# One recurrence over both 256-column blocks of a unit, with the carried terms added beforehand

### What is the reference?

```python
# x: 4 x 1024 tokens, D = 256; E = 512 channels, N = 16 states, 8 experts, top 2
xn = layernorm(x)
x = x + mamba(xn) + moe(xn)

def mamba(resid):                                  # the change acts here
    ...
    delta = softplus(xc @ wd1.T @ wd2.T + wd2_b)   # (B, L, E)
    Bm, Cm = xc @ wB.T, xc @ wC.T                  # (B, L, N)
    # for every channel e and state n, over the L = 1024 tokens of a sequence:
    h[l] = exp(delta[l, e] * A[e, n]) * h[l - 1] + delta[l, e] * xc[l, e] * Bm[l, n]
    y[l, e] = sum over n of h[l] * Cm[l, n]
    ...

def moe(x):     # each token goes to two of eight experts: silu(x @ W1) * (x @ V1) @ W2
    ...
```

### Which lines change?

The two scans of a unit become one over 512 columns that starts from zero. Column 0 of every decay buffer is set to zero once and is no longer written, so the scan starts afresh at each of the two blocks. What a carried state adds to the first column is made beforehand for all 16 states of a chunk and pair of blocks: ScalarE computes the first column's decays into `head`, GpSimd multiplies them by the carried states, and VectorE adds one unit's two numbers into the first columns of `bps` ahead of its scan. The inputs are now made two units ahead, right before the scan of the unit between; the last columns are kept after the scan has been issued, not ahead of it. Several waits are asked once for two units or only for a stage's first piece, or stand in another order, and `whole` shares the memory of `idx`.

```diff
+IN_SLOTS = 2
...
+def lead_steps(r):
+
+    return sum(k // 2 % CPB > 0 for k in range(r + 1))
+
+
+def led(w):
+
+    return sum(k // (2 * N) % CPB > 0 for k in range(w + 1))
...
             # ScalarE
-                at_least(act, s_scan, 2 * (w - EXP_SLOTS) + 2)
+                at_least(act, s_scan, w - EXP_SLOTS + 1)
                 for i in range(2):
                     e = 2 * q + i
-                    nc.scalar.activation(aexp[:, w % EXP_SLOTS, i, :], delta[:, c % 2, e, :], ACT.Exp,
+                    nc.scalar.activation(aexp[:, w % EXP_SLOTS, i, 1:CH], delta[:, c % 2, e, 1:CH], ACT.Exp,
                                          scale=Am[:, e, n:n + 1]).then_inc(s_a, 1)
+            def first_decays(w):
 
                 c, q, n = unit(w)
                 if q == 0:
+                    act.wait_ge(dlt, c + 1)
+                if c % CPB > 0:
+                    at_least(act, s_lead, lead_steps(w // N - 1))
+                    for i in range(2):
+                        e = 2 * q + i
+                        nc.scalar.activation(head[:, q, :, i], Am[:, e, :], ACT.Exp, scale=delta[:, c % 2, e, 0:1]).then_inc(s_a0, 1)
...
             for w in range(UNITS):
+                if (w + 2) % N == 0 and w + 2 < UNITS:
+                    first_decays(w + 2)
                 if w + EXP_AHEAD < UNITS:
                     exps(w + EXP_AHEAD)
...
             # GpSimd
+            nc.gpsimd.memset(aexp[:, :, :, 0:1], 0.0).then_inc(rows_start, 1)
...
+            def carried_heads(w):
+
+                c, q, n = unit(w)
+                if c % CPB > 0:
+                    pool.wait_ge(s_a0, 2 * lead_steps(w // N))
+                    pool.wait_ge(s_cc, carry_copies(w - 2 * N + N - 1))
+                    nc.gpsimd.tensor_tensor(head[:, q, :, :], head[:, q, :, :], carry[:, q, :, :], ALU.mult).then_inc(s_lead, 1)
...
             for w in range(UNITS):
+                if (w + 2) % N == 0 and w + 2 < UNITS:
+                    carried_heads(w + 2)
                 if w >= PART_LAG and w % 2 == 0:
                     parts((w - PART_LAG) // 2)
...
             # VectorE
+            def lead(w):
+
+                c, q, n = unit(w)
+                if c % CPB > 0:
+                    dve.wait_ge(s_b, w + 1)
+                    if n == 0:
+                        dve.wait_ge(s_lead, lead_steps(w // N))
+                    b = bps[w % IN_SLOTS][:, :, 0]
+                    v.tensor_tensor(b, b, head[:, q, n, :], ALU.add).then_inc(s_in, 1)
+
             def products(w):
 
-                dve.wait_ge(uu, w // N + 1)
-                dve.wait_ge(ld_bc[w // 2 % ROW_PAIRS], 16 * (w // 2 // ROW_PAIRS + 1))
-                at_least(dve, s_scan, 2 * (w - 2) + 2)
-                v.tensor_tensor(bps[w % 2][:, :, :], ups[:, :, :],
+                if w % 2 == 0:
+                    dve.wait_ge(ld_bc[w // 2 % ROW_PAIRS], 16 * (w // 2 // ROW_PAIRS + 1))
+                    at_least(dve, s_cc, carry_copies(w - STATE_SLOTS))
+                    if w % N == 0:
+                        dve.wait_ge(uu, w // N + 1)
+                at_least(dve, s_scan, w - IN_SLOTS + 1)
+                v.tensor_tensor(bps[w % IN_SLOTS][:, :, :], ups[:, :, :],
                                 bcr[:, w % (2 * ROW_PAIRS), 0:CH].unsqueeze(1).to_broadcast([P, 2, CH]), ALU.mult).then_inc(s_b, 1)
...
-            def scan(w, i):
+            def scan(w):
                 c, q, n = unit(w)
-                if i == 0:
+                dve.wait_ge(s_a, 2 * w + 2)
+                if c % CPB > 0:
+                    dve.wait_ge(s_in, led(w))
+                else:
                     dve.wait_ge(s_b, w + 1)
+                if w % 2 == 0:
                     at_least(dve, s_part, (w - STATE_SLOTS) // 2 + 1)
-                    at_least(dve, s_cc, carry_copies(w - STATE_SLOTS))
-                    if c % CPB > 0:
-                        dve.wait_ge(s_cc, carry_copies(w - 2 * N))
-                dve.wait_ge(s_a, 2 * w + i + 1)
-                first = 0.0 if c % CPB == 0 else carry[:, q, n, i:i + 1]
-                v.tensor_tensor_scan(hb[:, w % STATE_SLOTS, i, :], aexp[:, w % EXP_SLOTS, i, :], bps[w % 2][:, i, :],
-                                     first, ALU.mult, ALU.add).then_inc(s_scan, 1)
+                if w == 0:
+                    dve.wait_ge(rows_start, 1)
+                v.tensor_tensor_scan(hb[:, w % STATE_SLOTS].rearrange("p i t -> p (i t)"), aexp[:, w % EXP_SLOTS].rearrange("p i t -> p (i t)"),
+                                     bps[w % IN_SLOTS][:, :, :].rearrange("p i t -> p (i t)"), 0.0, ALU.mult, ALU.add).then_inc(s_scan, 1)
...
             scale_by_delta(0)
             products(0)
+            products(1)
             at = places_of("DVE")
             for w in range(UNITS):
+                scan(w)
                 if w % 2 == 1 and w >= 3:
                     keep_carry(w - 3)
-                scan(w, 0)
-                if (w + 1) % N == 0 and w + 1 < UNITS:
-                    scale_by_delta(w + 1)
-                if w + 1 < UNITS:
-                    products(w + 1)
-                scan(w, 1)
                 for piece in at[w]:
                     do(piece)
+                if (w + 2) % N == 0 and w + 2 < UNITS:
+                    scale_by_delta(w + 2)
+                if w + 1 < UNITS:
+                    lead(w + 1)
+                if w + 2 < UNITS:
+                    products(w + 2)
```

More of the change, by code:

```diff
@@ L208, in count_uses @@
     order = list(prologue())
-    for c in range(CHUNKS):
-        for place in pieces(c):
-            order += place
+    for place in places_of("PE"):
+        order += place
     order += epilogue()
@@ L275, in mamba_moe @@
         idx = sb("idx", [P, JT], I32)
-        whole = sb("whole", [P, TOPK * TT], I32)
         te = sb("te", [1, JT], I32)
+        whole = idx[:, 0:TOPK * TT]
         xch = sb("xch", [P, SUB, D])
@@ L289, in mamba_moe @@
         carry = sb("carry", [P, 2, N, 2])
+        head = sb("head", [P, 2, N, 2])
         aexp = sb("aexp", [P, EXP_SLOTS, 2, CH])
@@ L322, in mamba_moe @@
         ups = ctx.enter_context(nc.psum_tensor("ups", [P, 2, CH], F32))
-        bps = [ctx.enter_context(nc.psum_tensor(f"bps{i}", [P, 2, CH], F32)) for i in range(2)]
+        bps = [ctx.enter_context(nc.psum_tensor(f"bps{i}", [P, 2, CH], F32)) for i in range(IN_SLOTS)]
         yps = ctx.enter_context(nc.psum_tensor("yps", [P, SUB, 2 * P], F32))
@@ L338, in mamba_moe @@
         zero_set = sem("zero_set")
+        rows_start = sem("rows_start")
         xt_zero = sem("xt_zero")
@@ L374, in mamba_moe @@
         s_cc = sem("s_cc")
+        s_a0 = sem("s_a0")
+        s_lead = sem("s_lead")
+        s_in = sem("s_in")
         s_part = sem("s_part")
@@ L557, in exps @@
                     act.wait_ge(dlt, c + 1)
-                at_least(act, s_scan, 2 * (w - EXP_SLOTS) + 2)
+                at_least(act, s_scan, w - EXP_SLOTS + 1)
                 for i in range(2):
                     e = 2 * q + i
-                    nc.scalar.activation(aexp[:, w % EXP_SLOTS, i, :], delta[:, c % 2, e, :], ACT.Exp,
+                    nc.scalar.activation(aexp[:, w % EXP_SLOTS, i, 1:CH], delta[:, c % 2, e, 1:CH], ACT.Exp,
                                          scale=Am[:, e, n:n + 1]).then_inc(s_a, 1)
+            def first_decays(w):
+                c, q, n = unit(w)
+                if q == 0:
+                    act.wait_ge(dlt, c + 1)
[4 more added lines that the diff above has]
+                        nc.scalar.activation(head[:, q, :, i], Am[:, e, :], ACT.Exp, scale=delta[:, c % 2, e, 0:1]).then_inc(s_a0, 1)
             def fill_ups(w):
                 c, q, n = unit(w)
+                at_least(act, s_b, w)
                 if q == 0:
                     act.wait_ge(x2r, c + 1)
-                at_least(act, s_b, w)
                 nc.scalar.activation(ups[:, :, :], x2[:, c % 2, 2 * q:2 * q + 2, :], ACT.Copy).then_inc(xps, 1)
@@ L602, in do @@
                     b = "G" if q == 0 else "V"
-                    at_least(act, conv, KE * c)
                     if q == 0:
+                        at_least(act, conv, KE * c)
                         if c % CPB == 0:
@@ L611, in do @@
                         nc.scalar.activation(xin[:, :, 0:TAPS - 1], src, ACT.Copy).then_inc(halo, 1)
-                    act.wait_ge(halo, c + 1)
                     wait_full(act, b, piece)
+                    if q == 0:
+                        act.wait_ge(halo, c + 1)
                     nc.scalar.activation(xin[:, 2 * q:2 * q + 2, TAPS - 1:], bank[b][:, :].rearrange("p (k t) -> p k t", k=2),
@@ L619, in do @@
                     wait_taken(act, "G" if e < 2 else "V", ("B2", e // 2, c))
-                    at_least(act, brow_w, 32 * c)
+                    if e == 0:
+                        at_least(act, brow_w, 32 * c)
                     nc.scalar.activation(tap[:, 0, :], xin[:, e, 0:CH], ACT.Identity, bias=cb[:, e:e + 1], scale=cw[:, e, 0:1])
@@ L643, in do @@
```

(49 more changed lines are left out.)

### What did one profiled run look like?

The page is one execution under the profiler, slowest core; times in us unless marked ns, Lnnn a source line. Parts: engine busy times, 40 slices in busy tenths (PEclk is TensorE's granted clock), DMA queues, the critical chain, the costliest instruction groups (busy, mean ns, idle before and its releaser), DMA issues.

```text
span 1259.2 us, 20153 instructions
## 1 busy us (share of the span) xinstructions
PE 1067.6 (85%) x5406; PEld 798.1 (63%) x5406; DVE 1153.9 (92%) x2103; ACT 1035.5 (82%) x2223; POOL 1010.6 (80%) x626
## 2 busy tenths in 40 slices
PE   4378476488899989999999999899999999988866
PEld 3267375465666666676767676676766667666654
DVE  5986788789999899999999999999999999999995
ACT  4797398589898898889888898989889898988853
POOL 1498177668898989889898989889898898988764
PEclk8677697698999999999999999999999999999887
DMA  7476822744545454555545554555545455544545
GB/s 231 150 222 196 316 93 84 236 138 152 146 127 156 132 172 130 145 150 151 143 137 149 135 160 142 148 151 138 148 142 150 148 154 151 143 135 123 151 142 180
DMA packets 87119, 195.09 MB, mean 155 GB/s; under 512 B 11185, under 2 KB 47153, under 8 KB 86929
## 3 DMA queue, kind: packets, MB, share of 16 engines
q1 hardware_dynamic: 69008, 171.18, 41.6%
q0 software_dynamic: 17712, 22.55, 11.0%
q10 hardware_dynamic: 288, 0.07, 0.0%
HBM read 171.22 MB, written 26.48 MB: 157 GB/s over the span
## 4 chain that ended last, share of the span: by engine, by line
PE 33%; POOL 30%; issue 15%; ACT 13%; DVE 6%; DMA 2%; POOLq 0%; DVEq 0%; ACTq 0%; SPq 0%
POOL part L792 16%; PE yps L893 7%; PE bankH L1056 5%; PE bankX L1090 4%; ACT aexp L561 4%; POOL acc L854 4%; PE bankV L1080 4%; POOL tap L828 4%; PE bankG L933 3%; POOL scr L800 2%; PE bankV L933 2%; POOL x L830 2%; ACT L561 2%; DMA acc<-scr,idx 1%; ACT w L709 1%
## 5 line engine op out<-in xcount | busy, mean ns | idle before, releaser
L792 POOL TENSOR_TENSOR part<-hb,bcr 128x1024 f32<-128x1024 f32 x256 | 619.8, 2437 | 158.6 <-DVE hb L1193 125.8
L1193 DVE TENSOR_TENSOR_SCAN hb<-aexp,carry,bps 128x256 f32<-128x256 f32 x768 | 546.3, 736 | 17.5 <-ACT aexp L561 13.0
L561 ACT ACTIVATE aexp<-delta,Am 128x256 f32<-128x256 f32 x1024 | 443.3, 501 | 6.9 <-DVE hb L1193 4.1
L893 PE MATMUL yps<-idn,part 128*128 128x128 f32 x2048 | 295.3, 285 | 79.6 <-POOL part L792 63.0
L1172 DVE TENSOR_TENSOR bps<-ups,bcr 128x512 f32<-128x512 f32 x512 | 346.9, 678 | 4.5 <-DMA bcr<-brows 3.4
L893 PEld LDWEIGHTS yps<-idn,part 128*128 128x128 f32 x2048 | 247.4, 146 | 154.7 <-POOL part L792 73.7
L1193 DVE TENSOR_TENSOR_SCAN hb<-aexp,bps 128x256 f32<-128x256 f32 x256 | 167.7, 676 | 14.7 <-ACT aexp L561 13.6
L1090 PE MATMUL bankX<-w,scr 128*128 x568 | 138.7, 388 | 19.0 <-ACT scr L732 18.0
L1056 PE MATMUL bankH<-w,scr 128*128 x284 | 136.4, 603 | 3.1 <-issue 2.9
L1080 PE MATMUL bankV<-v,scr 128*128 x284 | 134.3, 595 | 2.3 <-ACT xin L614 1.9
L854 POOL DMA_INDIRECT acc<-scr,idx x71 | 114.0, 1605 | 24.1 <-DMA acc<-scr,idx 11.0
(11 more groups left out here) (181 smaller groups left out, 1621.7 us busy)
## 6 DMA issues: line engine op xcount, KB each, us to landing
bcr<-brows SPq DMA_DIRECT2D x256, 512.0 KB, 3.9
w<-in_W SPq DMA_DIRECT2D x2, 4096.0 KB, 20.5
xch<-in_x SPq DMA_DIRECT2D x16, 256.0 KB, 4.5
w<-in_x SPq DMA_DIRECT2D x4, 1024.0 KB, 9.7
xt<-scr SPq DMA_DIRECT2D x16, 256.0 KB, 2.7
acc<-scr SPq DMA_DIRECT2D x16, 256.0 KB, 2.9
v<-in_V SPq DMA_DIRECT2D x1, 4096.0 KB, 15.4
acc<-mst POOLq DMA_DIRECT2D x15, 256.0 KB
```

Source lines behind the costliest of these rows:

```text
L561: nc.scalar.activation(aexp[:, w % EXP_SLOTS, i, :], delta[:, c % 2, e, :], ACT.Exp, scale=Am[:, e, n:n + 1]).then_inc(s_a, 1)
L792: nc.gpsimd.tensor_tensor(part[:, slot:slot + 2, :, :], hb[:, state:state + 2, :, :], bcr[:, row:row + 2, CH:2 * CH].unsqueeze(2).to_broad ...
L893: mm = pe.matmul(yps[:, s, i * P:(i + 1) * P], part[:, w % (2 * PART_PAIRS), i, s * P:(s + 1) * P], idn[:, :], start=(n == 0 and s == 0 an ...
L1193: v.tensor_tensor_scan(hb[:, w % STATE_SLOTS, i, :], aexp[:, w % EXP_SLOTS, i, :], bps[w % 2][:, i, :], first, ALU.mult, ALU.add).then_inc ...
```

### What were the times without the change?

| | |
|---|---|
| time, median of three runs | 1264.36 us |
| span of the profiled execution | 1259.2 us |
| TensorE busy | 1067.6 us (85%) |
| VectorE busy | 1153.9 us (92%) |
| ScalarE busy | 1035.5 us (82%) |
| GpSimd busy | 1010.6 us (80%) |

### Did it help?

New time over old: 1.0061, so slower.

The changed kernel takes 1271.05 us (median of six runs, 1267.08 to 1273.64) where the kernel before, on the same chips, takes 1263.59 us (1261.70 to 1264.89). The ratio is 1.0061, with a 95% interval of 1.0047 to 1.0075: about 7.5 us were lost. The profiled execution took 1272.54 us, its span is 1270.5 us.

A forecast was written before the change was run, and what follows sets the result against it. VectorE and TensorE were taken to bound the steady stretch together, each busy 153.13 of 160 us. Of 26 us net saved on VectorE about half, 12 to 14 us, would arrive: 1251 us, 8 in 10 between 1228 and 1272.

The forecast's parts named there:

- the prediction's sum: VectorE: 31 us saved on carried units, about 5 us lost on others; about half of the net reaches the end.
- the case named against it: GpSimd, 90% busy, makes carried columns late; VectorE stalls 1 us 24 times, kernel about 1275 us; chance of slower 0.23.
- The step on VectorE's unit: Next products wait for the merged scan's very end: 1.21 us in place of 1.29; 0.08 us saved per carried unit.
- The expected 26 us: Net saving on VectorE: 31 us over 384 carried units less about 5 us over 128 units without a carry.
- TensorE as the second limit: Steady stretch: TensorE, busy 153.13 of 160 us like VectorE, lets through about half of VectorE's saving, 12 to 14 us.
- The named danger: VectorE stalls 1 us each of 24 times for GpSimd's carried columns: about 1275 us; chance of slower 0.23.
- The prediction's other side: Slower outcome, chance 0.23: GpSimd takes the carried columns in its own order, VectorE stalls 24 times, about 1275 us.

### Why was the prediction wrong?

The prediction was 1251 us, 13 us less than before; measured were 1271 us, 7.5 us more. That lies just inside the predicted range of 1228 to 1272 us, by the width of the range and not by its reasons.

**What made the kernel slower.** The making of the carried terms did. ScalarE's first-column decays (48 of about 0.31 us) and GpSimd's multiplications by the carried states (24 of about 0.25 us) stand in the order of these engines ahead of work that TensorE and VectorE wait for: GpSimd's products by C, and ScalarE's refill of the inputs' multiplicand at the end of a chunk. With the making of these terms left out, and VectorE's new order kept, the kernel took 1263.51 us, 0.9998 of the kernel before (0.9988 to 1.0008), where the change as it was took 1.0061. In the prediction's sum this work stood at nothing; it had a price only in the case named against it.

How the loss divides between the two engines stays open. With only GpSimd's order swapped, so that the product goes ahead of the terms, the kernel took 1.0028: by the times GpSimd's order is worth about half of the loss. The traces do not show where that half lies: over eight chunks in the middle of the kernel it is 577.9 us before the change, 582.6 us after, 582.3 us with the swap and 578.9 us without the terms. There the decays on ScalarE, which the swap leaves in place, still hold the refill up: at a chunk end VectorE waited 0.71 us for it with the swap or without it, and 0.33 us without the terms. That either delay alone can hold a chunk end up would fit all these runs, but no run moved both out of the way.

**The step on VectorE's unit failed.** The prediction gave the merged scan 1.21 us, which is what it took (1.209). But it let the next products start at the scan's very end and take 0.58 us, so that a carried unit would become 0.08 us shorter and one without a carry 0.04 us longer. Measured, the products start 0.13 us behind the end of the scan that they wait for (0.03 to 0.04 us where the copy of the last columns stood between) and the next scan follows 0.60 to 0.61 us later. Units without other work came out at 1.85 and 1.94 us: carried ones almost as before, since every second of them had taken 1.94 us and not 1.87, those without a carry some 0.11 us longer. The expected 26 us were 0 (1130.4 us before and 1130.7 us after over all units, waits for others taken off). Before the change the products of the next unit ran between the two scans of a unit, and neither waited for its neighbour; the merging took that overlap away. The merging itself did help: two zero-start scans in the place of the one made the changed kernel 0.9% slower.

**TensorE as the second limit held, but it let less through.** The prediction let half of VectorE's saving through. When the old scans were started from zero, 48 us less of scanning shortened the kernel by 10 us, a fifth; in a window of 160 us in the middle TensorE stayed at 153 us busy. Time added on VectorE arrived to a larger part: of the 26 us that two scans in place of one should cost, 11 us came. Before the change VectorE had been busy for 153 us of that window as well, and busy time alone would have named it the place to save. The Trainium skill, in "Perfetto Trace Analysis", § Identifying the Most-Contended Engine, advises to optimize the engine of highest occupancy first, and for VectorE it takes the share of busy time as the measure. By that VectorE leads with 92% of the span, and the run without carried starts returned a fifth of what was taken from it, so here the measurement decides.

**The named danger was half right.** The prediction's other side was that GpSimd makes the carried terms in its own order and VectorE stalls for them, 1 us 24 times, 1275 us. GpSimd did make them in its own order, but VectorE never waited for them (0.0 us before its additions): GpSimd waited itself, for ScalarE's decays, 9.8 us in eleven waits at chunk ends, and at one of these TensorE went on 0.85 us later. The danger was looked for on the wrong engine, as a wait for the new result and not as a delay of what stands behind it. That 1275 us comes close to the measured time is luck, since the stalls that it was made of did not occur.

**What looked like the whole cause and was not.** VectorE's wait for ScalarE's refill of the inputs' multiplicand rose from 3.7 to 17.8 us. With the refill issued ahead of the decays it fell to 6.8 us and the kernel took 1.0085 of before, no faster: GpSimd's wait for the decays rose from 9.8 to 18.7 us. Without the carried terms 12.8 us of the wait remained, most of it in the first three chunks, and the time was that of before.

### What carries over to other kernels?

A small helper that is handed to an engine with time to spare still takes a place in that engine's order: ask what stands behind it there and who waits for that, and put it behind the work that the slowest engine needs. Two instructions merged into one lose the work that ran between them; with two buffers the writer of the next input then waits for the very instruction just issued, and the unit's start-to-start distance, not the sum of durations, tells what is won. Before saving time on the busiest engine, take the time away in a crude way that leaves work out, and see how much of it reaches the end.

### What did the runs show of the hardware?

With a third input buffer added, in SBUF, a scan of 128x512 that reads decays and inputs both from SBUF took 2.01 us on the mean and up to 4.83 us; with inputs in PSUM 1.21 us, never more than 1.22 us in that run. It was not SBUF alone: the 27 such scans during which GpSimd ran nothing took 1.21 us. GpSimd's products by C were no longer for it (2.41 us on the mean; 2.45 in the changed kernel), but its multiplications of 128x256 rose from 0.74 to 0.87 us. The addition to two columns of the same buffer, two SBUF inputs as well, took up to 4.05 us, where it took 0.15 us with the buffer in PSUM. The Trainium skill, in "SBUF — State Buffer", § Who interferes with whom, states that a VectorE instruction with two SBUF inputs contends with a GpSimd instruction that reads SBUF, and that the order of issue decides which of the two blocks the other. The scans' durations agree with the first; no run here tells the order apart.

A scan with a carried start costs about 60 ns more than one from zero (736 and 676 ns for 256 columns), and one of 512 columns from zero 1.209 us, about 2.08 ns for each column past 256.
